# Unread TensorE products in the first and last stretches of a transformer layer kernel

## The chip, the cores and the metric

The kernel runs on one core of a Trainium2 chip. The metric is the device time of one execution in microseconds (us); of several executions the median counts.

## What is computed

One layer over 32 batches of 512 tokens with 256 channels, all in float32: attention with 16 heads of 16 channels, rotary positions and an ALiBi bias, and then a feed-forward part, each behind a layer norm and with a residual.

```python
qkv = (x @ qkv_w.T).reshape(B, N, 3, H, D).transpose(2, 0, 3, 1, 4)
q, k, v = (qkv[0], qkv[1], qkv[2])
q = q * cos + _rotate_half(q) * sin
k = k * cos + _rotate_half(k) * sin
attn = jnp.einsum('bhqd,bhkd->bhqk', q, k) * SCALE
attn = attn + alibi[None]
w = jax.nn.softmax(attn, axis=-1)
out = jnp.einsum('bhqk,bhkd->bhqd', w, v)
...
x = x + _L0_attn_ref(_layernorm(x), ...)
x = x + _L0_ffn_ref(_layernorm(x), ...)
```

## The kernel before

Work is laid out in **slots**, one for each of the 512 heads (32 batches of 16), from slot -21 to slot 523. In slot n TensorE computes three things for three different heads: the **scores** of head n (`max_scores`, L477), from which VectorE takes the row maxima (L716); the **transposed scores** of head n - 11 (`exp_scores`, L487; `T_LAG` is 11), to which VectorE adds the bias of the diagonal (L726) and of which ScalarE takes the exponentials (L979); and the weighted values of head n - 12 (`weighted_values`, L500). So slots 0 to 10 have scores alone, slots 11 to 511 have both, and slots 512 to 522 have transposed scores alone. Each of the two kinds comes in four pieces of 128 rows by 512 columns, two in each half of a slot. Between them stand quarters of the projections (`project_qk` L441, `linear` L454), transposes of tokens (L428) and of maxima (L510), at half slots that tables of numbers give (`QK`, `V`, `PROJ`, `FFN`, `XT`, `X2T`).

The operands of the scores lie in `at`. A head has 64 of the 128 partitions, the lower half for an even head and the upper half for an odd one, and the heads come in groups of eight: head 0 and head 8 each wait for the copies of their group into `at` (semaphore `stacked`, copies L1193, which GpSimd's sums L1148 to L1155 feed).

PSUM is laid out in banks of 512 float32. `ps_s` has two banks for scores and `ps_t` four for transposed scores. The scores of heads 0 to 10 are put into `ps_t` too, which nobody else uses yet (`scores_bank`), so that TensorE can be four pieces ahead of VectorE there; from head 11 on they go to `ps_s`. Each engine takes its own instructions in the order of the program. The waits that matter here stand in `max_scores` (piece k waits until VectorE has done k - 3 pieces, or from head 11 on k - 1) and in `exp_scores` (head 0 waits for the copies of the turned maxima into `at`, L926, semaphore `max_placed`).

`keep_busy(count)` (L549) is there before the change: products of the identity and a piece of the weights that nobody reads, in the last stretch behind the last head only. Each one stands in the trace as two pairs of weight load and matmul, for its data is float32.

Of the kernel before, what the change touches and what calls it, by code (L numbers as in the profile page):

```python
# [11 lines left out]
P = 128  # L12
NB, N, C = 32, 512, 256
H, D = 16, 16
T = N // P
# [3 lines left out]
NH = NB * H  # L19
# [21 lines left out]
T_LAG, PV_LAG = 11, 12  # L41
# [84 lines left out]
def layer(nc, x, qkv_w, proj_w, proj_b, slopes, w, wb, v_r, c_r, consts, out):  # L126
    ctx = ExitStack()
    with ctx:
        def sb(name, shape, dt=F32):
            return ctx.enter_context(nc.sbuf_tensor(name, shape, dt))  # L130

        def ps(name, shape, dt=F32):
            return ctx.enter_context(nc.psum_tensor(name, shape, dt))

        def sem(name):
            return ctx.enter_context(nc.semaphore(name))


        ident = sb("ident", [P, P])
# [5 lines left out]
        wqkv_t = sb("wqkv_t", [P, KC, 3 * C])  # L145
# [47 lines left out]
        ps_s = ps("ps_s", [P, 2, N])  # L193
# [40 lines left out]
        max_done = sem("max_done")  # L234
# [109 lines left out]
        def half_at(slot, begin):  # L344

            hb, off = divmod(slot - begin, 8)
            return hb if off == 0 and 0 <= hb < 2 * NB else None
# [37 lines left out]
        def scores_bank(n, t):  # L385

            return ps_t[:, t, :] if n < T_LAG else ps_s[:, t % 2, :]

        def head_at(slot, begin):
            return slot - begin if 0 <= slot - begin < NH else None  # L390

        def operand(n, s):

            b, h = divmod(n, H)
            f, i, r = h // 8, h % 8 // 2, h % 2
            return at[r * HALF:(r + 1) * HALF, b % 2, f, i, s, :]
# [9 lines left out]
        def tensor_program():  # L406
            pe = nc.tensor

            def misc_bank(kind, b=0, u=0):
                if "misc" in emptied_by:  # L410
                    emptied, count = emptied_by["misc"]
                    pe.wait_ge(emptied, count)
                return bank_at(kind, b, u)
# [46 lines left out]
            def max_scores(n, t):  # L460
                k = T * n + t
                if t == 0 and n == 0:
                    pe.wait_ge(first_rows, 16 * 2)
                if t == 0 and n == 8:
                    pe.wait_ge(second_rows, 16 * 2)
                if t == 0 and n == H:
                    pe.wait_ge(other_rows, 16 * 4)
                if t == 0 and n % H == 0 and n >= 2 * H:
                    pe.wait_ge(max_cleared, 32 * (n // H - 1))
                if t == 0 and n % 8 == 0:  # L470
                    pe.wait_ge(stacked, 16 * PARTS * (n // 8 + 1))
                if n < T_LAG:
                    if k >= T:
                        pe.wait_ge(max_done, k - T + 1)
                elif n > T_LAG or t >= 2:
                    pe.wait_ge(max_done, k - 1)
                pe.matmul(scores_bank(n, t), operand(n, 0)[:, t * P:(t + 1) * P], operand(n, 1),  # L477
                          start=True, stop=True).then_inc(s_done, 1)

            def exp_scores(n, j):  # L480
                if n % 8 == 0 and j == 0:
                    pe.wait_ge(max_placed, 32 * (n // 8 + 1))
                if n == 0:
                    pe.wait_ge(max_done, T * (T_LAG - 1) + j + 1)
                elif j % 2 == 0:
                    pe.wait_ge(exp_done, 2 * n + j // 2 - 1)
                pe.matmul(ps_t[:, j, :], operand(n, 1)[:, j * P:(j + 1) * P], operand(n, 0),  # L487
                          start=True, stop=True).then_inc(t_done, 1)
# [24 lines left out]
            def turn_weights():  # L513

                pe.wait_ge(weights_loaded, 16 * len(weights))
                for kc in range(KC):
                    for a in range(6):
                        ins = pe.transpose(flat_t[:, (kc * 6 + a) * P:(kc * 6 + a + 1) * P],
                                           wq_nat[:, a, kc * P:(kc + 1) * P], ident[:, :])
                ins.then_inc(qkv_turned, 1)  # L520
# [9 lines left out]
            def finish_weights():  # L530

                pe.wait_ge(proj_ordered, 1)
                for kc in range(KC):
                    for a in range(2):
                        ins = pe.transpose(ps_s[:, kc, a * P:(a + 1) * P], proj_turn[:, a, kc, :], ident[:, :])
                ins.then_inc(weights_turned, 1)
                pe.wait_ge(prepared, 2)
                for kc in range(KC):
                    for a in range(2):
                        dst = flat_o[:, kc * C + a * P:kc * C + (a + 1) * P]  # L540
                        pe.matmul(dst, vc_t[:, kc * P:(kc + 1) * P], vc_t[:, C + a * P:C + (a + 1) * P],
                                  start=True, stop=False)
                        ins = pe.matmul(dst, w_nat[:, a, kc * P:(kc + 1) * P], ident[:, :], start=False, stop=True)
                ins.then_inc(prepared, 1)

            def keep_busy(count):

                for _ in range(count):
                    pe.matmul(ps_s[:, 1, :], ident[:, :], wqkv_t[:, 0, 0:N], start=True, stop=True)  # L549

            turn_weights()
            for slot in range(FIRST_SLOT, END_SLOT):
                n, nt, nv = head_at(slot, 0), head_at(slot, T_LAG), head_at(slot, PV_LAG)
                hb = half_at(slot, 8)
                if slot == -12:
                    pe.wait_ge(qkv_scaled, 1)
                if slot == -8:
                    finish_weights()
                if slot == -4:
                    pe.wait_ge(prepared, 5)  # L560
                    pe.wait_ge(act_weights, 1)
                for half in range(2):
                    now = 2 * slot + half
                    for t in (2 * half, 2 * half + 1):
                        if n is not None:
                            max_scores(n, t)
                        if nt is not None:
                            exp_scores(nt, t)
                    for u in range(2):
                        b, quarters = due(now, *V[u])  # L570
                        for quarter in quarters:
                            if quarter == 0:
                                bank = misc_bank("v", b, u)
                            linear(quarter, bank, "v", b, u, xt, wqkv_t[:, :, 2 * C:3 * C], xt_done, KC * (b + 1),
                                   v_staged)
                        b, quarters = due(now, *PROJ[u])
                        for quarter in quarters:
                            if quarter == 0:
                                bank = misc_bank("proj", b, u)
                            linear(quarter, bank, "proj", b, u, attn_t, proj_t, attn_done, KC * (b + 1), x1_done)  # L580
                        b, quarters = due(now, *FFN[u])
                        for quarter in quarters:
                            if quarter == 0:
                                bank = misc_bank("ffn", b, u)
                            linear(quarter, bank, "ffn", b, u, x2t, ffn_t, x2t_done, KC * (b + 1), y_done)
                    for c in range(4):
                        b, quarters = due(now, *QK[c])
                        for quarter in quarters:
                            if quarter == 0:
                                bank = misc_bank("qk")  # L590
                            project_qk(4 * b + c, quarter, bank)
                    for kc in range(KC):
                        b, quarters = due(now, XT[kc])
                        if b is not None:
                            turn_tokens("xt", b, kc, x_hat, xhat_done, b + 1, xt_done)
                            if b == 0:
                                turn_factors(kc)
                        b, quarters = due(now, X2T[kc])
                        if b is not None:
                            turn_tokens("x2t", b, kc, x_hat2, xhat_done2, b + 1, x2t_done)  # L600
                    if hb is not None and half == 1:
                        max_rows(hb)
                    if nv is not None:
                        weighted_values(nv, 2 * half)
                        weighted_values(nv, 2 * half + 1)
# [738 lines left out]
```

## Time and profile before

| | |
|---|---|
| median of 3 runs | 2073.22 us (2067.47 to 2078.94) |
| the profiled execution | 2063.88 us |
| its span in the trace | 2062.6 us |
| mean granted clock of TensorE | 0.992 of full speed |
| TensorE busy | 98% of the span |
| VectorE busy | 92% |
| ScalarE, GpSimd busy | 74%, 63% |

The profiled execution took 1.3 us more than its span, which goes from the first to the last instruction. The granted clock is 1.00 at 2.4 GHz and 0.50 at 1.2 GHz; a window's value is the mean over it. Window rows give for each engine the busy time in us, with the number of instructions in brackets, in the order TensorE matmuls (PE), TensorE weight loads (PEld), VectorE (DVE), ScalarE (ACT), GpSimd (POOL).

### The profile page before, as it was taken

The page shows a single profiled execution, that of the slowest core. Times are in us where ns is not written, and L with a number is a line of the kernel's source. Part 1 is how long each engine was busy: PE and PEld are TensorE (multiplying, and loading weights), DVE is VectorE, ACT ScalarE, POOL GpSimd, SP SyncE. Part 2 cuts the span into 40 slices and gives each one's busy share as a digit, 9 for nine tenths or more (in the row PEclk, how much of TensorE's full clock was granted, in tenths as well). Part 3 has the DMA queues.
Part 4 walks back from the last instruction along what each step waited for, and adds up shares of the span by engine and source line. Part 5 has one row for each costly group of instructions (what it writes and reads, how often), then busy time and mean ns, then how long its engine had stood idle before and what let it go on. Part 6 is the DMA issues. An engine that isn't in the chain of part 4 may idle for free.

```text
span 2062.6 us, 77965 instructions
## 1 busy us (share of the span) xinstructions
PE 2011.3 (98%) x31552; PEld 1143.4 (55%) x31552; DVE 1891.4 (92%) x5430; ACT 1523.3 (74%) x2548; POOL 1307.5 (63%) x1096
## 2 busy tenths in 40 slices
PE   5999999999999999999999999999999999999997
PEld 2455555555555555555555555555555555555554
DVE  5899999999999999999999999999999999999973
ACT  2477777787777787777777777777877778777663
POOL 5557666667666677766676766676766666766522
PEclk8999999999999999999999999999999999999999
DMA  4443443444343444334444344344344344443421
GB/s 145 118 116 105 118 118 110 120 134 120 111 112 112 123 127 126 109 113 120 110 128 129 106 118 121 106 125 136 101 126 117 108 118 136 111 119 104 109 65 38
DMA packets 177766, 236.55 MB, mean 115 GB/s; under 512 B 30349, under 2 KB 115709, under 8 KB 177405
## 3 DMA queue, kind: packets, MB, share of 16 engines
q1 hardware_dynamic: 164400, 226.33, 39.0%
q10 hardware_dynamic: 13004, 5.23, 1.0%
q8 instruction: 249, 4.08, 0.8%
q14 instruction: 113, 0.92, 0.1%
HBM read 53.48 MB, written 18.86 MB: 35 GB/s over the span
## 4 chain that ended last, share of the span: by engine, by line
PE 89%; DVE 4%; issue 2%; DMA 1%; ACT 1%; POOL 1%; SPq 0%; ACTq 0%; DVEq 0%; POOLq 0%
PE ps_s L477 29%; PE ps_o L500 21%; PE ps_misc L454 17%; PE ps_misc L441 13%; PE ps_misc L428 3%; PE ps_t L487 3%; DVE junk L716 2%; PE ps_misc L510 2%; DVE attn_t L742 1%; DMA at<-halves 1%; PE ps_t L477 0%; ACT pt L979 0%; DMA at<-turned 0%; DVE row_max L716 0%; DVE ps_t L726 0%
## 5 line engine op out<-in xcount | busy, mean ns | idle before, releaser
L716 DVE CUSTOM_DVE_ANT_1 junk<-ps_s,alibi 128x512 bf16<-128x512 f32 x1972 | 1284.0, 688 | 107.5 <-PE ps_s L477 83.7
L979 ACT ACTIVATE pt<-ps_t 128x1024 f32<-128x1024 f32 x1024 | 1048.9, 1025 | 411.1 <-DVE ps_t L726 403.0
L487 PE MATMUL ps_t<-at 64*128 64x512 f32 x2048 | 765.3, 453 | 8.4 <-ACT pt L979 4.3
L477 PE MATMUL ps_s<-at 64*128 64x512 f32 x2004 | 761.8, 457 | 2.9 <-DMA at<-halves 0.9
L500 PE MATMUL ps_o<-pt,v_one 128*17 128x128 f32 x16384 | 638.8, 273 | 0.2
L500 PEld LDWEIGHTS ps_o<-pt,v_one 128*17 128x17 f32 x16384 | 443.6, 98 | 193.5 <-issue 46.0
L726 DVE SCALAR_TENSOR_TENSOR ps_t<-behind,slope,ps_t 128x256 f32<-128x256 f32 x1024 | 492.1, 481 | 15.7 <-PE ps_t L487 15.6
L477 PEld LDWEIGHTS ps_s<-at 64*128 64x128 f32 x2004 | 334.4, 184 | 248.5 <-issue 117.3
L487 PEld LDWEIGHTS ps_t<-at 64*128 64x128 f32 x2048 | 339.4, 184 | 20.3 <-ACT pt L979 12.6
L1148 POOL TENSOR_TENSOR halves<-rope_a,swapped 128x512 fp32r<-128x512 f32 x126 | 159.6, 1288 | 250.8 <-DMA swapped<-rope_b 250.8
L441 PE MATMUL ps_misc<-xt,wqkv_t 128*32 128x256 f32 x4096 | 309.3, 392 | 3.2 <-DVE ps_o L779 1.1
L1127 POOL TENSOR_TENSOR rope_b<-raw,rope_sin 128x512 f32<-128x512 f32 x128 | 164.4, 1284 | 184.0 <-ACT raw L961 180.2
L441 PEld LDWEIGHTS ps_misc<-xt,wqkv_t 128*32 128x32 f32 x4096 | 92.0, 109 | 144.9 <-issue 81.8
L716 DVE DVE_READ_ACCUMULATOR2_ANT row_max<- 128x1 f32 x2048 | 169.6, 83 | 0.0
L1129 POOL TENSOR_TENSOR rope_a<-raw,rope_cos 128x512 f32<-128x512 f32 x128 | 164.2, 1283 | 0.0
L1155 POOL TENSOR_TENSOR halves<-rope_a,halves 128x512 fp32r<-128x512 f32 x126 | 159.8, 1292 | 0.0
L1151 POOL TENSOR_TENSOR rope_a<-rope_a,swapped 128x512 f32<-128x512 f32 x126 | 159.5, 1288 | 0.0
L454 PE MATMUL ps_misc<-wqkv_t,xt 128*32 128x256 f32 x2048 | 144.1, 388 | 0.7 <-ACT raw L961 0.7
L1091 POOL TENSOR_TENSOR max<-row_max,ones 128x32 fp32r<-128x32 f32 x64 | 15.4, 240 | 200.7 <-DVE row_max L716 200.7
L454 PE MATMUL ps_misc<-proj_t,attn_t 128*32 128x256 f32 x1984 | 132.8, 385 | 7.1 <-DVE attn_t L742 7.1
L454 PE MATMUL ps_misc<-ffn_t,x2t 128*32 128x256 f32 x1984 | 132.7, 385 | 0.5 <-DVE y L750 0.4
L961 ACT COPY raw<-ps_misc 128x512 f32<-128x512 f32 x128 | 74.7, 584 | 48.0 <-PE ps_misc L441 45.4
(116 smaller groups left out, 1705.1 us busy)
## 6 DMA issues: line engine op xcount, KB each, us to landing
at<-halves SPq DMA_DIRECT2D x192, 512.0 KB, 4.0
swapped<-rope_b SPq DMA_DIRECT2D x256, 128.0 KB, 2.5
x_in<-in_L_attn_x_dram SPq DMA_DIRECT2D x32, 512.0 KB, 5.7
num<-o_sb SPq DMA_DIRECT2D x512, 32.0 KB, 2.3
spread<-recip_dram SPq DMA_DIRECT2D x127, 128.0 KB
x_res<-in_L_attn_x_dram SPq DMA_DIRECT2D x31, 512.0 KB, 4.2
out_dram<-y SPq DMA_DIRECT2D x31, 512.0 KB, 3.2
at<-turned SPq DMA_DIRECT2D x60, 64.0 KB
```

What stands on the lines that cost most here:

```text
L441: ins = pe.matmul(bank[q * QUARTER:(q + 1) * QUARTER, columns], wqkv_t[:, kc, col:col + QUARTER], xt[:, kc, columns], start=(kc == 0), sto ...
L454: ins = pe.matmul(bank[q * QUARTER:(q + 1) * QUARTER, part * C:(part + 1) * C], src[:, kc, tok:tok + QUARTER], weight[:, kc, :], start=(kc ...
L477: pe.matmul(scores_bank(n, t), operand(n, 0)[:, t * P:(t + 1) * P], operand(n, 1), start=True, stop=True).then_inc(s_done, 1)
L487: pe.matmul(ps_t[:, j, :], operand(n, 1)[:, j * P:(j + 1) * P], operand(n, 0), start=True, stop=True).then_inc(t_done, 1)
L500: ins = pe.matmul(ps_o[32 * t:32 * t + D + 1, hh, :], v_one[:, b % 2, j, h, :], pt[:, h % 2, j, t * P:(t + 1) * P], start=(j == 0), stop=( ...
L716: dve.tensor_tensor_reduce(unused, scores_bank(n, t), table, 1.0, LOWEST, ALU.add, ALU.max, row_max[:, hb % 2, t, hh:hh + 1]).then_inc(max ...
L726: dve.scalar_tensor_tensor(out=blocks, in0=pattern, scalar=slope8[:, h:h + 1], in1=blocks, op0=ALU.mult, op1=ALU.add).then_inc(diag_done, 1)
L979: act.activation(pt[:, h % 2, 2 * pair:2 * pair + 2, :], ps_t[:, 2 * pair:2 * pair + 2, :], ACT.Exp).then_inc(exp_done, 1)
L1127: pool.tensor_tensor(rope_b[:, q_or_k, :], raw[:, :], rope_sin[:, :], ALU.mult) \
L1129: pool.tensor_tensor(rope_a[:, q_or_k, :], raw[:, :], rope_cos[:, :], ALU.mult) \
L1148: pool.tensor_tensor(halves[:, s, 0, :], rope_a[:, s, :], swapped[:, s, :], ALU.add) \
L1155: pool.tensor_tensor(halves[:, s, 1, :], rope_a[:, s, :], halves[:, s, 0, :].bitcast(F32), ALU.subtract).then_inc(low_done, 1)
```

## The change

Four pieces, all on TensorE. Nine unread float32 products are issued ahead of slot 0. In slots 0 to 10 each score is followed by an unread score, with the operands of the other head of the pair (`n ^ 1`, so the other 64 partitions) and into `ps_s`. In slot 11 the first score of head 11 gets a wait that it did not have (42 pieces done by VectorE), and five unread float32 products stand behind it, ahead of the first transposed score. In slots 513 to 522 each transposed score is followed by an unread score, after one wait for the last maximum. (`ps_s` is not in use there.) Nothing that is read is computed otherwise.

```diff
@@ max_scores
                 if n < T_LAG:
                     if k >= T:
                         pe.wait_ge(max_done, k - T + 1)
+                elif n == T_LAG and t == 0:
+                    pe.wait_ge(max_done, k - 2)
                 elif n > T_LAG or t >= 2:
                     pe.wait_ge(max_done, k - 1)
@@ tensor_program
+            def unread_scores(n, t):
+
+                pe.matmul(ps_s[:, (n ^ 1) % 2, :], operand(n ^ 1, 0)[:, t * P:(t + 1) * P], operand(n ^ 1, 1),
+                          start=True, stop=True)
+
+            def unread_products(count):
+
+                for _ in range(count):
+                    pe.matmul(ps_s[:, 1, :], ident[:, :], wqkv_t[:, 0, 0:N], start=True, stop=True)
...
+                if slot == 0:
+                    unread_products(9)
...
                         if n is not None:
                             max_scores(n, t)
+                            if n < T_LAG:
+                                unread_scores(n, t)
+                        if slot == T_LAG and t == 0:
+                            unread_products(5)
                         if nt is not None:
                             exp_scores(nt, t)
+                            if slot > NH:
+                                if slot == NH + 1 and t == 0:
+                                    pe.wait_ge(max_done, T * NH)
+                                unread_scores(nt, t)
```

The line numbers of the kernel after are two higher for what was there: scores L479, transposed scores L489, weighted values L502; the unread scores are L555 and the unread products L561. TensorE's matmuls from the last projection quarter ahead of slot 0 through the first half of slot 0 and on, before:

```order
L441 MATMUL ps_misc<-xt,wqkv_t 32x256 x12
L477 MATMUL ps_t<-at 128x512 x2
L441 MATMUL ps_misc<-xt,wqkv_t 32x256 x4
L477 MATMUL ps_t<-at 128x512 x4
L454 MATMUL ps_misc<-wqkv_t,xt 32x256 x8
```

The same place now:

```order
L441 MATMUL ps_misc<-xt,wqkv_t 32x256 x12
L561 MATMUL ps_s<-wqkv_t,ident 128x512 x9
L479 MATMUL ps_t<-at 128x512
L555 MATMUL ps_s<-at 128x512
L479 MATMUL ps_t<-at 128x512
L555 MATMUL ps_s<-at 128x512
L441 MATMUL ps_misc<-xt,wqkv_t 32x256 x4
```

The products stand between the last quarter and the first score, and each score has an unread one behind it.

TensorE at the border of slots 10 and 11, where head 0's transposed scores (to `ps_t`) begin beside head 11's scores (to `ps_s`), before:

```order
L510 MATMUL ps_misc<-ident,max 16x128 x4
L477 MATMUL ps_t<-at 128x512 x8
L477 MATMUL ps_s<-at 128x512
L487 MATMUL ps_t<-at 128x512
L477 MATMUL ps_s<-at 128x512
```

The same place now, from the last unread score of slot 10:

```order
L555 MATMUL ps_s<-at 128x512
L479 MATMUL ps_s<-at 128x512
L561 MATMUL ps_s<-wqkv_t,ident 128x512 x5
L489 MATMUL ps_t<-at 128x512
L479 MATMUL ps_s<-at 128x512
```

The five products came between head 11's first score and head 0's first transposed one.

## Rows read from the trace of the kernel before

**Rows 1.** The page, its head and part 1: span, busy us, share, instructions.
```profile
span 2062.6 us, 77965 instructions
...
PE 2011.3 (98%) x31552; PEld 1143.4 (55%) x31552; DVE 1891.4 (92%) x5430; ACT 1523.3 (74%) x2548; POOL 1307.5 (63%) x1096
```

**Rows 2.** Windows by stage: length, each engine's busy us, clock, DMA share, GB/s.
```profile
51.00:72.00 21.00, 18.39 (x109) 7.68 (x109) 21.00 (x69) 2.95 (x5) 12.98 (x12) 1.00 0.61 167
72.00:84.00 12.00, 9.44 (x81) 4.73 (x83) 7.15 (x22) 7.19 (x20) 7.43 (x6) 0.57 0.21 71
1994.00:2040.00 46.00, 38.19 (x587) 20.60 (x584) 16.58 (x36) 30.61 (x47) 7.83 (x7) 1.00 0.13 32
```

**Rows 3.** Windows of 2 us, same columns, ahead of and behind the first score.
```profile
36.00:38.00 2.00, 0.00 (x0) 0.00 (x0) 1.68 (x3) 0.00 (x0) 0.15 (x1) 0.98 0.69 259
38.00:40.00 2.00, 0.00 (x0) 0.00 (x0) 0.00 (x0) 0.00 (x0) 2.00 (x2) 0.50 0.55 208
...
48.00:50.00 2.00, 2.00 (x20) 1.00 (x21) 1.60 (x6) 0.22 (x1) 0.12 (x1) 0.96 0.87 195
```

**Rows 4.** Timeline of the first scores: start, length, engine, line, [idle before <-releaser].
```profile
33.81 1.50 PE L441 MATMUL ps_misc<-xt,wqkv_t 128*32 128x256 f32 x24 [0.71 <-ACT v_one L918]
...
42.69 1.19 PE L477 MATMUL ps_t<-at 64*128 64x512 f32 x2 [7.38 <-DMA at<-halves]
43.59 0.69 DVE L716 CUSTOM_DVE_ANT_1 pt<-ps_t,alibi 128x512 bf16<-128x512 f32 x1 [5.91 <-issue]
43.81 1.08 PE L441 MATMUL ps_misc<-xt,wqkv_t 128*32 128x256 f32 x8
...
45.75 0.69 DVE L716 CUSTOM_DVE_ANT_1 pt<-ps_t,alibi 128x512 bf16<-128x512 f32 x1 [0.85 <-PE ps_t L477]
...
48.61 0.69 DVE L716 CUSTOM_DVE_ANT_1 pt<-ps_t,alibi 128x512 bf16<-128x512 f32 x1 [0.33 <-PE ps_t L477]
...
50.26 0.69 DVE L716 CUSTOM_DVE_ANT_1 pt<-ps_t,alibi 128x512 bf16<-128x512 f32 x1 [0.34 <-issue]
```

**Rows 5.** Timeline: single instructions of the fp32 products at the end.
```profile
2045.60 0.19 PEld L549 LDWEIGHTS ps_s<-wqkv_t,ident 128*128 128x128 f32 x1 [0.24 <-issue]
2046.03 0.19 PEld L549 LDWEIGHTS ps_s<-wqkv_t,ident 128*128 128x128 f32 x1 [0.24 <-issue]
```

**Rows 6.** Timeline: two scores, and the next two, a projection quarter between them.
```profile
57.94 0.73 PE L477 MATMUL ps_t<-at 64*128 64x512 f32 x2
...
59.17 0.73 PE L477 MATMUL ps_t<-at 64*128 64x512 f32 x2
```

**Rows 7.** Timeline and line L1193: the copy that head 8 waits for.
```profile
58.77 1.24 SPq L1193 DMA_DIRECT2D at<-halves  x2
...
64.20 0.73 PE L477 MATMUL ps_t<-at 64*128 64x512 f32 x2
...
DMA to landing us min/median/max: 3.1/3.1/4.3
```

**Rows 8.** Timeline around the first transposed score.
```profile
69.96 0.49 PE L477 MATMUL ps_s<-at 64*128 64x512 f32 x1
...
72.27 0.69 DVE L716 CUSTOM_DVE_ANT_1 junk<-ps_s,alibi 128x512 bf16<-128x512 f32 x1
...
74.27 0.79 PE L487 MATMUL ps_t<-at 64*128 64x512 f32 x1 [3.81 <-DMA at<-turned]
...
75.24 0.69 DVE L716 CUSTOM_DVE_ANT_1 junk<-ps_s,alibi 128x512 bf16<-128x512 f32 x1 [2.28 <-PE ps_s L477]
...
82.41 1.07 PE L441 MATMUL ps_misc<-xt,wqkv_t 128*32 128x256 f32 x16
```

**Rows 9.** Timeline of TensorE later: scores beside transposed scores.
```profile
87.28 0.49 PE L477 MATMUL ps_s<-at 64*128 64x512 f32 x1
87.30 0.50 PE L487 MATMUL ps_t<-at 64*128 64x512 f32 x1
...
87.96 1.07 PE L454 MATMUL ps_misc<-wqkv_t,xt 128*32 128x256 f32 x16
```

## The prediction

> **What bounds the kernel now.** I read the page first: TensorE is busy in 98% of a span of 2062.6 us [rows 1]. So one expects that any product added to it costs time, and the question is whether these do. Then the windows by stage: between 51 and 72 us (slots 2 to 10, scores alone) VectorE is busy 21.00 of 21.00 us and TensorE 18.39, at clock 1.00; between 72 and 84 us both have holes and the clock is 0.57; between 1994 and 2040 us, where there are no more scores, TensorE is busy 38.19 of 46 us, and the clock is 1.00 all the same [rows 2]. The 2 us windows show how the clock is lost: TensorE does nothing from 35.3 us on, the clock is 0.98 at 36 to 38 and 0.50 at 38 to 40, and it is back only at 48 to 50 (0.96) [rows 3]. The timeline gives what TensorE waits for: 7.38 us for the copy of head 0's operands [rows 4], and 3.81 us for the copy of the turned maxima [rows 8]. The change can thus only give back what half clock costs at these two places; some 1,900 us between them and the end are untouched.
>
> **Nine products ahead of slot 0.** No row stands for them there, but the same product stands at the end: its two instructions follow each other by 0.43 us at full clock (2045.60, 2046.03) [rows 5]. Nine are 18 x 0.43 = 7.7 us. They start when the last projection quarter ahead of them has been issued, about 35.2 us (33.81 + 1.50, less the 0.1 by which the next one overlaps), and end at 42.95. The copy lands just ahead of 42.69 [rows 4]. So the first score starts 0.25 us late, but at full clock.
>
> The Trainium skill's page "TensorE: Matmul & The Clock Gate", section "Back-to-back issue gap", gives N/2.4 + 2.5 ns for a matmul of N columns at full clock, which would be 216 ns for 512 columns. By it the nine products would end at 39.1 us, leave 3.6 us idle ahead of the copy, and might lose the clock again; the trace has 430 ns for each of these float32 instructions, and I go by the trace.
>
> At half clock VectorE had its first piece at 43.59 and its ninth at 50.26; 36 pieces later, at 72.27 [rows 8], the distance had been 22.01/36 = 0.611 us. Eight pieces at that rate are 4.89 us, it took 6.67, so 1.78 us were lost, 1.52 of them in three holes (0.85, 0.33, 0.34) [rows 4]. Now the first piece starts at about 43.55: the score starts 0.25 us late but is about 0.3 us shorter (0.79 against 0.49, first matmuls in [rows 8]). The projections between are halved too, but the sixteen ahead of the ninth piece still leave a hole of about 0.3 us. So VectorE is 1.5 us early at the ninth piece.
>
> It can't keep all of that. Head 8's scores start at 64.20, in a row with what is ahead of them; their own copy is the second of two issued from 58.77 to 60.01, about 59.4, and took at most 4.3 us: it lands by 63.7 [rows 7]. That is 0.5 us of slack. The copy comes itself out of a chain (projection quarter, ScalarE, GpSimd, swap copies, GpSimd) whose first link, the eight matmuls at 43.81 that take 1.08 us at half clock [rows 4], would end 0.65 us earlier (start 43.6, and 0.57 us). So heads from 8 on move by 0.5 + 0.65, about 1.15 us at most.
>
> **44 unread scores in slots 0 to 10.** They take no time if they run beside the scores. The row for that is a neighbour's: from head 11 on a score and a transposed score, of an even and an odd head, start 0.02 us apart, and four of them need 0.68 us to the next product (87.28 to 87.96) [rows 9]. Two scores alone and a quarter of 0.57 us take 1.23 (57.94 to 59.17), so the two scores 0.66 [rows 6]. The price is 0.02 us a half slot, 22 x 0.02 = 0.44 us, and VectorE's 0.611 x 2 = 1.22 hides all but perhaps 0.1. Bounds: nothing below, and above a full serial place of 0.33 us for each one (half of 0.66). I take 0.1, because the pair is the same shape on the same halves of the array. Sum at the end of slot 10: 1.05 us early.
>
> **Wait and five products in slot 11.** Head 11's first score ran at 69.96 without a wait [rows 8]. Now it waits for 42 pieces; VectorE ends those two pieces ahead of 72.27, at 71.05, less the 1.05 gained, so 70.0. Behind it: all of TensorE's queue. The score takes 0.35 us of issue, the products 10 x 0.43 = 4.3, and the first transposed score starts at 74.7. The copy it needed would now land at about 74.2 less 1.05 = 73.1. So the train of products is 1.6 us longer than the wait it fills, and the transposed score stands 0.4 us behind the 74.27 of before. VectorE, which then needs head 11's second score from behind it, idles: that is the wait that takes the place of the DMA's.
>
> From there the clock pays. Before, 74.27 to 82.41 is 8.14 us for slot 11 and half of slot 12 [rows 8], at 0.50 up to about 82. Step by step at full clock: first score to VectorE 0.65 instead of 0.97 (75.24 - 74.27); two pieces, a diagonal, two pieces (VectorE's and ScalarE's own time, the same as before) to the last pair; two pairs of slot 12 at 0.34 less 0.79 each; sixteen projection matmuls 0.9 less than their 1.07 x 2; sixteen of the weighted values 0.4 less; a pair 0.4 less. I get 5.8 us, 2.3 saved. Net of the 0.4 that is 1.9 us early, and TensorE is the bound from then on, so it is kept.
>
> **40 unread scores in slots 513 to 522.** Same pair, same 0.02 us, 20 half slots: 0.4 us, of which half lies in TensorE's idle 7.8 us [rows 2]. The clock there is 1.00 already, so nothing comes back. The wait for the last maximum is met. Cost 0.2.
>
> **Sum.** -1.9 + 0.2 = -1.7 us. The profiled execution (2063.88 us, span 2062.6 and 1.3 around it) would take 2062.2. The median of the runs is 9.3 us above that execution, so I put the time at 2073.2 - 1.7 = 2071.5.
>
> **Rivals.**
> *The trains are too long* (0.15). If the copy for head 8 doesn't move, VectorE is only 0.5 us early at slot 11, the transposed score starts at 75.3, 1.0 late, and the saving of 2.3 less 0.2 leaves 1.1; if head 0's products also run longer than 0.43 apiece, nothing is left. For it: both trains end behind their copies by my own working. Time 2072 to 2074.
> *The unread scores don't overlap* (0.05), the case on the other side. Then 44 x 0.33 = 14.5 us go into 29.6 us in which TensorE has hardly 4 free (18.39 of 21 busy), so 10 to 11 are added there, and 40 x 0.33 = 13 at the end, less 7.8 idle, 5 more: with the 1.7 gained, 2087. It is slower by 0.5% from 0.14 us on for each of the 84. Against it: the starts 0.02 us apart.
> *They overlap in part* (0.06): 0.05 us each, 4 us in all, 2075.
> *Other executions lose the clock where this one doesn't* (0.08). The runs lie between 2067 and 2079, the profiled one at 2063.88, and something must make the difference. Candidate: the last stretch, where TensorE is 83% busy, or slots 5 to 10. If the unread scores hold the clock there, all executions come to this one's time: 2062 to 2066. The Trainium skill's page "TensorE: Matmul & The Clock Gate", section "What's actually happening", says that the gate's watch does not begin with the kernel, so where the clock turns can vary between executions; no row of one execution shows this. Against it: the clock is 1.00 in all windows of both stretches.
> *Forecast, 1 to 3 us faster* (0.66).
>
> **Range and chances.** The runs before spread over 11.5 us, about 0.5%, which is also about what a measurement here can tell from no change (10.4 us). The forecast with that spread is 2065.7 to 2077.3; down to the fourth case and up to the third it becomes 2063 to 2078. Faster by over 0.5% needs the best end of the fourth case: 0.05. Slower needs the second: 0.05. The rest, 0.90, is within 0.5%.
>
> **What would show it.** The clock of the windows from 36 to 50 and 72 to 84 us near 1.00; the unread products 0.43 us apart, the first score at about 42.95; an unread score starting within 0.05 us of its score; no VectorE hole between the first and eighth piece; the first transposed score at about 74.7, waiting for TensorE's own products and not for a copy; the span 1 to 3 us shorter. I am wrong if an unread score moves the next score, if the clock falls inside a train of products, or if the runs' spread changes.

## Result and the profile after

| | before | after |
|---|---|---|
| median | 2070.58 us (10 runs, 2063.70 to 2078.94) | 2062.82 us (10 runs, 2060.84 to 2065.81) |
| ratio | | 0.9957, 95% interval 0.9944 to 0.9970 |
| profiled execution | 2063.88 us, span 2062.6, clock 0.992 | 2064.41 us, span 2063.1, clock 0.997 |

The kernel became 7.8 us faster (6.2 to 11.6 by the interval), and its runs lie within 5 us where they lay within 15. The two profiled executions show none of it: the one after has the longer span by 0.5 us. The one before was at the fast end of its runs, the one after at the slow end. Its mean clock is 0.005 higher all the same: part of what came back lies between 36 and 43 us, where TensorE had nothing to do before but wait, so a mean clock says little across two different kernels.

The page after, its head and part 1, beside [rows 1]:

```profile
span 2063.1 us, 78189 instructions
...
PE 2022.0 (98%) x31664; PEld 1149.0 (56%) x31664; DVE 1892.5 (92%) x5430; ACT 1523.1 (74%) x2548; POOL 1307.1 (63%) x1096
```

TensorE is busy 11 us longer. The windows after, those of [rows 3] first and then those of [rows 2]:

```profile
36.00:38.00 2.00, 2.00 (x5) 0.86 (x5) 2.00 (x5) 0.00 (x0) 0.00 (x0) 1.00 0.31 119
38.00:40.00 2.00, 2.00 (x6) 0.95 (x5) 0.43 (x1) 0.00 (x0) 1.40 (x2) 1.00 0.56 207
48.00:50.00 2.00, 2.00 (x24) 0.93 (x16) 1.89 (x7) 0.59 (x1) 0.28 (x1) 1.00 0.85 188
51.00:72.00 21.00, 18.53 (x140) 7.95 (x141) 20.36 (x67) 2.95 (x5) 13.01 (x12) 0.99 0.58 158
72.00:84.00 12.00, 11.04 (x55) 4.86 (x56) 5.34 (x17) 6.74 (x19) 7.43 (x6) 0.78 0.30 80
1994.00:2040.00 46.00, 39.66 (x646) 21.55 (x644) 17.84 (x39) 31.54 (x48) 7.84 (x7) 1.00 0.13 31
```

The clock is now 1.00 where it was 0.50 at 38 us. Between 72 and 84 us it is 0.78, not near 1.00. From 1994 to 2040 us it was 1.00 and still is, with TensorE busy 1.5 us longer.

The timeline of the first scores (beside [rows 4]; L479 and L555 are scores and unread scores, L561 products, L738 VectorE's pieces):

```profile
35.80 7.99 PE L561 MATMUL ps_s<-wqkv_t,ident 128*128 128x512 f32 x18
...
43.73 0.50 PE L479 MATMUL ps_t<-at 64*128 64x512 f32 x1
43.73 0.50 PE L555 MATMUL ps_s<-at 64*128 64x512 f32 x1
...
44.37 0.69 DVE L738 CUSTOM_DVE_ANT_1 pt<-ps_t,alibi 128x512 bf16<-128x512 f32 x1 [5.94 <-issue]
...
48.65 0.69 DVE L738 CUSTOM_DVE_ANT_1 pt<-ps_t,alibi 128x512 bf16<-128x512 f32 x1
...
49.46 0.69 DVE L738 CUSTOM_DVE_ANT_1 pt<-ps_t,alibi 128x512 bf16<-128x512 f32 x1
```

The eighteen instructions are 0.44 us apart and end where the first score starts. The unread score starts with its score, and it does not move the next one: from one pair to the next, with a projection quarter between them, it is 1.23 us with unread scores (below) as it was without ([rows 6]).

```profile
57.15 0.49 PE L479 MATMUL ps_t<-at 64*128 64x512 f32 x1
...
58.38 0.49 PE L479 MATMUL ps_t<-at 64*128 64x512 f32 x1
```

VectorE has no hole up to the eighth piece and 0.2 us ahead of the ninth: nine pieces start within 5.09 us, before 6.67.

Around the first transposed score, beside [rows 8]:

```profile
71.24 0.50 PE L479 MATMUL ps_s<-at 64*128 64x512 f32 x1 [0.73 <-DVE row_max L738]
71.67 6.25 PE L561 MATMUL ps_s<-wqkv_t,ident 128*128 128x512 f32 x10
...
74.38 0.34 PEld L561 LDWEIGHTS ps_s<-wqkv_t,ident 128*128 128x128 f32 x1 [0.52 <-issue]
75.19 0.19 PEld L561 LDWEIGHTS ps_s<-wqkv_t,ident 128*128 128x128 f32 x1 [0.47 <-issue]
75.62 0.19 PEld L561 LDWEIGHTS ps_s<-wqkv_t,ident 128*128 128x128 f32 x1 [0.24 <-issue]
...
77.86 0.50 PE L489 MATMUL ps_t<-at 64*128 64x512 f32 x1
...
78.53 0.69 DVE L738 CUSTOM_DVE_ANT_1 junk<-ps_s,alibi 128x512 bf16<-128x512 f32 x1 [5.51 <-PE ps_s L479]
```

The train takes 6.25 us, not 4.3: the weight loads at 74.38 and 75.19 are still 0.8 us apart, those at 75.19 and 75.62 are 0.43. The clock fell right at the start of the train, and the first transposed score starts at 77.86 where it was 74.27. VectorE waited 5.5 us.

### The profile page after: what moved, and what is told of

It reads as the page before. It is cut to its first block, busy times and chain, and to the rows that moved or that the text cites. A ratio compares the mean times of both kernels' runs of the same rounds, so it can differ in the third digit from the quotient of the medians.

```text
span 2063.1 us, 78189 instructions
## 1 busy us (share of the span) xinstructions
PE 2022.0 (98%) x31664; PEld 1149.0 (56%) x31664; DVE 1892.5 (92%) x5430; ACT 1523.1 (74%) x2548; POOL 1307.1 (63%) x1096
## 4 chain that ended last, share of the span: by engine, by line
PE 89%; DVE 4%; issue 2%; ACT 1%; POOL 0%; DMA 0%; SPq 0%; DVEq 0%; POOLq 0%
PE ps_s L479 30%; PE ps_o L502 21%; PE ps_misc L454 17%; PE ps_misc L441 13%; PE ps_misc L428 3%; PE ps_t L489 3%; DVE junk L738 2%; PE ps_misc L512 2%; DVE attn_t L764 1%; ACT pt L1001 0%; DVE ps_t L748 0%; DVE row_max L738 0%; PE ps_t L678 0%; PE ps_t L638 0%; PE ps_s L551 0%
## 5 line engine op out<-in xcount | busy, mean ns | idle before, releaser
L738 DVE CUSTOM_DVE_ANT_1 junk<-ps_s,alibi 128x512 bf16<-128x512 f32 x1972 | 1283.6, 688 | 108.7 <-PE ps_s L479 85.8
L489 PE MATMUL ps_t<-at 64*128 64x512 f32 x2048 | 763.8, 452 | 4.6 <-ACT pt L1001 4.3
L479 PE MATMUL ps_s<-at 64*128 64x512 f32 x2004 | 760.1, 456 | 3.5 <-DVE row_max L738 2.7
L502 PE MATMUL ps_o<-pt,v_one 128*17 128x128 f32 x16384 | 638.8, 273 | 0.2
L502 PEld LDWEIGHTS ps_o<-pt,v_one 128*17 128x17 f32 x16384 | 443.6, 98 | 193.4 <-issue 45.9
L479 PEld LDWEIGHTS ps_s<-at 64*128 64x128 f32 x2004 | 334.1, 184 | 249.0 <-issue 117.1
L489 PEld LDWEIGHTS ps_t<-at 64*128 64x128 f32 x2048 | 338.9, 184 | 16.7 <-ACT pt L1001 12.5
L738 DVE DVE_READ_ACCUMULATOR2_ANT row_max<- 128x1 f32 x2048 | 169.1, 83 | 0.0
L983 ACT COPY raw<-ps_misc 128x512 f32<-128x512 f32 x128 | 74.7, 584 | 46.5 <-PE ps_misc L441 43.9
```

What stands on the lines that cost most here:

```text
L502: ins = pe.matmul(ps_o[32 * t:32 * t + D + 1, hh, :], v_one[:, b % 2, j, h, :], pt[:, h % 2, j, t * P:(t + 1) * P], start=(j == 0), stop=( ...
L738: dve.tensor_tensor_reduce(unused, scores_bank(n, t), table, 1.0, LOWEST, ALU.add, ALU.max, row_max[:, hb % 2, t, hh:hh + 1]).then_inc(max ...
```

## Experiments

Each experiment was timed beside runs of the kernel before on its chip. Four groups shared a chip: e1 to e4 (kernel before 2070.4 us), e5 to e8 (2067.8), e9 to e12 (2070.3), e13 and e14 (2069.4). So ratios are compared across groups, times within one. A figure used below is the **rest**: from the start of the last score (slot 511) to the end of the span. It is 2062.6 - 1993.7 = 68.9 us in the first profile of the kernel before.

### e1: the kernel before once more

No edit.

> The kernel before, once more, for the spread of its executions and a second profile of it. Theory A (the gain is clock that other executions of the kernel before lose and the profiled one did not): its executions lie 3 to 15 us above 2063, their mean granted clock is below 0.992, and the two go together, about 10 us for 0.005 of clock; a second profile shows a stretch at 1.2 GHz that the first one did not have. Theory B (the gain is time outside of TensorE's clock, a different wait or a copy): the clock is 0.992 in all of them, whatever their time.

2070.93 us (2060.99 to 2080.12, 12 runs), ratio 1.0002 (0.9980 to 1.0025), mean clocks from 0.979 to 0.994. Theory A, though not in every execution: the fastest, 2060.99 us, has 0.994. The profiled execution was the slowest, 2080.12 us, clock 0.979. Its windows:

```profile
51.00:72.00 21.00, 20.44 (x90) 7.83 (x89) 15.24 (x49) 2.29 (x4) 10.43 (x10) 0.64 0.52 150
72.00:90.00 18.00, 16.68 (x105) 7.79 (x104) 14.12 (x44) 8.30 (x22) 9.93 (x8) 0.56 0.30 91
...
2014.00:2022.00 8.00, 7.24 (x120) 3.86 (x117) 3.03 (x6) 5.05 (x10) 0.00 (x0) 1.00 0.11 19
2022.00:2036.00 14.00, 13.45 (x111) 6.23 (x111) 2.94 (x6) 10.27 (x21) 7.33 (x5) 0.54 0.06 11
2036.00:2050.00 14.00, 13.61 (x148) 7.24 (x150) 2.94 (x6) 5.07 (x6) 0.00 (x0) 0.61 0.02 5
```

The clock, 1.00 from 51 to 72 us in the first profile, is 0.64 here, and VectorE, busy 21.00 us there, is busy 15.24. At the end, where the first profile has 1.00 up to 2040 us, it is 0.54 and 0.61. The timeline of TensorE at that place (transposed scores L487, weighted values L500):

```profile
2018.65 0.73 PE L487 MATMUL ps_t<-at 64*128 64x512 f32 x2
2019.31 0.63 PE L500 MATMUL ps_o<-pt,v_one 128*17 128x128 f32 x16
2020.55 0.73 PE L487 MATMUL ps_t<-at 64*128 64x512 f32 x2 [0.61 <-ACT pt L979]
...
2022.26 0.73 PE L487 MATMUL ps_t<-at 64*128 64x512 f32 x2 [0.41 <-ACT pt L979]
...
2024.15 1.22 PE L487 MATMUL ps_t<-at 64*128 64x512 f32 x2 [0.29 <-ACT pt L979]
2025.29 1.06 PE L500 MATMUL ps_o<-pt,v_one 128*17 128x128 f32 x16
```

TensorE had waited for ScalarE by 0.61 and 0.41 us a half slot, and then a pair takes 1.22 us instead of 0.73 and the weighted values 1.06 instead of 0.63. The rest is 78.9 us, 10.0 more; the other 6.2 of the 16.2 us between the two spans were lost ahead of it, for the last score starts at 1999.87 us instead of 1993.70. Over 113 executions of the kernel before, those of the first three groups, time and mean clock have a correlation of -0.94, 1.2 us for each 0.001; the 23 with a clock above 0.9915 took 2060.4 to 2064.9 us, the 8 up to 0.9825 took 2075.8 to 2080.1.

### e2, e3: the change without its end, and its end alone

```diff
-                            if slot > NH:
-                                if slot == NH + 1 and t == 0:
-                                    pe.wait_ge(max_done, T * NH)
-                                unread_scores(nt, t)
```

> The unread scores of slots 513 to 522 are left out, the rest of the change stays. Theory A1 (the clock is lost in the first 90 us): as the kernel after, ratio 0.996, 2061 to 2066 us. Theory A2 (the clock is lost in the last stretch): as the kernel before, ratio 0.999 to 1.000, spread of over 10 us.

e3 keeps these four lines and drops the others: the nine and five products, the unread scores of slots 0 to 10, and the wait.

> Only the unread scores of slots 513 to 522. Theory A1: ratio 1.000, spread as before. Theory A2: ratio 0.996 to 0.997, executions within 5 us, mean clock above that of the kernel before only in that stretch. My prediction had this piece at +0.2 us.

e2: 2071.47 us (2069.76 to 2075.59), ratio 1.0006 (0.9990 to 1.0023). e3: 2065.88 us (2061.78 to 2071.29), ratio 0.9979 (0.9961 to 0.9998). Theory A2: nothing measurable is gained without the end. But e3 gains half or more of what the whole change does (0.21% for 0.43 and, in e9, 0.30), and its runs lie within 9.5 us, not the 5 expected. The windows of e2 over its end:

```profile
2014.00:2018.00 4.00, 2.91 (x37) 1.58 (x38) 0.98 (x2) 4.00 (x14) 0.00 (x0) 1.00 0.02 4
2018.00:2022.00 4.00, 3.67 (x37) 1.83 (x36) 0.98 (x2) 4.00 (x10) 1.46 (x3) 0.59 0.00 0
2022.00:2036.00 14.00, 14.00 (x108) 6.76 (x111) 3.23 (x7) 6.77 (x9) 5.87 (x3) 0.50 0.07 13
```

TensorE is busy 2.91 of 4 us from 2014 to 2018, and the clock falls in the next window. Its rest is 77.6 us. The windows of e3, at the front and at the end:

```profile
51.00:72.00 21.00, 18.87 (x110) 7.89 (x109) 21.00 (x71) 2.94 (x5) 12.95 (x12) 0.94 0.60 167
72.00:84.00 12.00, 8.78 (x67) 4.29 (x71) 6.74 (x20) 6.73 (x19) 7.43 (x6) 0.54 0.20 63
2014.00:2022.00 8.00, 5.62 (x84) 2.89 (x84) 1.96 (x4) 8.00 (x22) 1.22 (x2) 1.00 0.01 2
2022.00:2036.00 14.00, 13.29 (x228) 7.53 (x228) 4.41 (x9) 8.95 (x11) 6.13 (x3) 1.00 0.08 15
```

Lost in front, kept at the end; the rest is 66.7 us, and the execution took 2061.78.

### e4: the nine products alone

> Only the nine unread products ahead of slot 0. My prediction's sum gives -1.2 us (ratio 0.9994). Theory A1 with the loss at the first score: ratio 0.997 to 0.998 and a narrower spread; with the loss later, or Theory A2: ratio 0.999 to 1.000 and the spread of before.

2068.57 us (2065.47 to 2073.56), ratio 0.9992 (0.9973 to 1.0012): the interval holds all three readings. In its profile the clock is 1.00 from 32 to 54 us and 0.50 from 56 to 84, so in this execution the nine products held the clock only as far as their own stretch. The rest is 73.9 us, with the clock at 0.50 from 2022 to 2040.

### e5 to e7: without the five, without the nine, without both

> The change without the five products of slot 11 (its wait stays). In the profile of the kernel after the train took 6.25 us and the clock fell inside it, so that the first transposed score started at 77.9 us. If the train is a loss: 1 to 3 us below the kernel after, 2060 to 2062 us. If it holds the clock in other executions: 1 to 3 us above, 2064 to 2066, with a wider spread. My prediction's own terms (train 1.6 us too long, 2.3 saved) give +0.7 us.

> The change without the nine products ahead of slot 0. My prediction's term: 1.05 us are lost again, 2064. If a clock lost ahead of the first score stays lost through the score slots in some executions, as the stretch from 56 to 86 us of the second profile of the kernel before: 2 to 4 us above the kernel after, and a wider spread.

> Only the unread scores, first and last; neither train of products. If the trains are worth something together, above both e5 and e6: 2065 to 2067. If the unread scores of slots 0 to 10 do the work of the first stretch: as the kernel after, 2062 to 2064. As e3 (2065.9) if neither holds the clock there.

| left out | median, runs | ratio |
|---|---|---|
| e5: five products | 2061.79 (2058.90 to 2065.72) | 0.9975 (0.9964 to 0.9986) |
| e6: nine products | 2064.84 (2061.54 to 2067.85) | 0.9989 (0.9976 to 1.0003) |
| e7: both | 2065.61 (2064.02 to 2069.99) | 0.9988 (0.9974 to 1.0002) |

On one chip, with no train of five, the nine products are worth 3.8 us in the medians (e5 against e7; ten of e5's twelve executions are faster than the fastest of e7), and the five seem worth 0.8 beside none (e6 against e7), which the runs can't tell from nothing. In e6's and e7's profiles the clock is 0.50 around 42 to 46 us, in e5's it is not. e5's time is the one forecast for "the train is a loss", but its chip was a faster one, and its ratio, 0.9975, is not below those of the kernel after on two other chips (0.9957 and, in e9, 0.9970). So that five products are worse than none isn't shown; e9 and e10 compare five with three.

### e8, e12: which of the unread scores at the end

e8 has them in slots 517 to 519 alone:

```diff
-                            if slot > NH:
-                                if slot == NH + 1 and t == 0:
+                            if NH + 5 <= slot <= NH + 7:
+                                if slot == NH + 5 and t == 0:
```

> The change with unread scores at the end in slots 517 to 519 alone (12 of 40), where TensorE waits for ScalarE and is busy 5.60 of 8 us. If the clock is lost there and only there, as the profiles of e1, e2 and e4 have it at 2018 to 2022 us: as the kernel after, 2062 to 2065 us, clock 1.00 from 1994 to 2038. If the whole stretch needs them: back to 2068 to 2072, as e2.

2064.62 us (2063.74 to 2068.76), ratio 0.9990 (0.9974 to 1.0006), rest 69.9 us, clock 1.00 from 1994 to 2038. Its ratio can't be told from 1, but no execution took over 2068.8 us, where the kernel before took up to 2079.25 on that chip. e12 has them in the seven other slots:

```diff
-                            if slot > NH:
+                            if slot > NH and not NH + 5 <= slot <= NH + 7:
```

> The reverse of e8: unread scores at the end in the seven other slots (28 of 40), not in slots 517 to 519, where TensorE waits for ScalarE. If the place decides: the clock falls near 2018 to 2022 us, and the time is that of e2, 2069 to 2073 us. If the number of products decides: as the kernel after, 2062 to 2064.

2063.49 us (2061.60 to 2068.23), ratio 0.9966 (0.9952 to 0.9980), rest 68.4 us, clock 1.00 there too; the kernel after on that chip took 2063.87 (e9). My reading that only the ScalarE-bound slots matter is refuted: in these profiles either set holds the clock by itself.

### e9, e10: the kernel after again, and a shorter train

```diff
-                            unread_products(5)
+                            unread_products(3)
```

> The kernel after once more, on the chip of the next three: 2061 to 2066 us, mean clock 0.996 to 0.998, ratio 0.995 to 0.998.

> Three products in slot 11 instead of five, 2.6 us at full clock, which end ahead of the copy. If the train is too long (e5, without it, took 2061.8 us): 0.5 to 1.5 us below the kernel after, and the first transposed score waits for the copy again. If its length is what holds the clock: as e5 or above, with the clock at 0.50 behind 73 us in the profile.

e9: 2063.87 us (2061.24 to 2067.34, 12 runs), ratio 0.9970 (0.9957 to 0.9984). e10: 2060.78 us (2058.46 to 2064.41, 8 runs), ratio 0.9951 (0.9934 to 0.9968), the lowest of all kernels: its median is 3.1 us under e9's, twice what I expected at most. Six of its eight executions are faster than e9's fastest, though the intervals of the two ratios overlap from 0.9957 to 0.9968. Around the train, e9:

```profile
71.20 4.56 PE L561 MATMUL ps_s<-wqkv_t,ident 128*128 128x512 f32 x10
75.69 0.50 PE L489 MATMUL ps_t<-at 64*128 64x512 f32 x1
```

and e10:

```profile
70.12 0.49 PE L479 MATMUL ps_s<-at 64*128 64x512 f32 x1 [0.72 <-DVE row_max L738]
70.54 2.84 PE L561 MATMUL ps_s<-wqkv_t,ident 128*128 128x512 f32 x6
...
73.50 0.18 PEld L489 LDWEIGHTS ps_t<-at 64*128 64x128 f32 x1 [0.94 <-DMA at<-turned]
73.50 0.50 PE L489 MATMUL ps_t<-at 64*128 64x512 f32 x1
...
77.04 1.07 PE L441 MATMUL ps_misc<-xt,wqkv_t 128*32 128x256 f32 x16
...
79.14 1.07 PE L441 MATMUL ps_misc<-xt,wqkv_t 128*32 128x256 f32 x16
```

With the clock held, five products take 4.56 us and the first transposed score starts at 75.69; three take 2.84, and it starts at 73.50, when the copy has landed: its weight load had waited for it, as expected. The next sixteen projection matmuls take 1.07 us in e10. Its windows:

```profile
51.00:72.00 21.00, 18.92 (x139) 7.93 (x138) 20.64 (x68) 2.95 (x5) 12.68 (x12) 1.00 0.63 172
72.00:84.00 12.00, 10.92 (x140) 5.45 (x138) 8.84 (x26) 9.38 (x22) 9.53 (x8) 1.00 0.25 87
```

This is the one profile with 1.00 from 51 to 84 us.

### e11: without the unread scores of slots 0 to 10

```diff
-                            if n < T_LAG:
-                                unread_scores(n, t)
```

> The change without the 44 unread scores of slots 0 to 10; both trains and the end stay. If they hold the clock there (it was 0.50 from 56 to 86 us in the second profile of the kernel before and in e4's): 2 to 4 us above the kernel after, mean clock 0.992 to 0.996. If they do nothing: as the kernel after. If they cost time (my prediction: 0.1 us), below it.

2066.98 us (2063.35 to 2076.26), ratio 0.9988 (0.9971 to 1.0004); 3.1 us above e9 on the same chip: six of its twelve executions are slower than e9's slowest, though the intervals of the ratios overlap from 0.9971 to 0.9984. The windows of its profile in front (2072.41 us, one of the slower executions):

```profile
51.00:72.00 21.00, 20.96 (x94) 8.52 (x95) 15.06 (x48) 2.17 (x4) 10.42 (x10) 0.54 0.52 151
72.00:84.00 12.00, 11.57 (x22) 5.17 (x21) 6.90 (x22) 3.46 (x14) 8.16 (x7) 0.53 0.32 92
```

VectorE is busy 15.06 of the first 21 us, as in e1 (15.24). The first transposed score starts at 85.6 us. Over 51 to 72 us the clock is 0.95 or more in all eleven profiles of kernels with these 44; in the five without them (before, e1, e3, e4, e11) it is 1.00, 0.64, 0.94, 0.59 and 0.54. So they are not only free: they keep the clock where VectorE is the bound and TensorE has gaps.

### e13, e14: two other fronts without the unread scores of the end

> The kernel of e2 (no unread scores at the end) with three products in slot 11 instead of five. If the clock at the end is lost by what this kernel does there, whatever came before: all executions 2068 to 2073, 3 us below e2. If it depends on when the end is reached: two groups of executions, some near 2060 and some near 2069, or all near 2061.

e13 is e2 with `unread_products(3)`. e14 has only the unread scores of slots 0 to 10, and the wait in slot 11.

> Only the unread scores of slots 0 to 10 (and the wait of slot 11); no train, nothing at the end. If the first stretch's spread is what spreads the end: 2062 to 2075 in more than one group. If not: as e2, 2069 to 2076, one group.

e13: 2069.74 us (2061.25 to 2075.18), ratio 1.0001 (0.9983 to 1.0020), clocks from 0.989 to 0.998. e14: 2071.29 us (2060.71 to 2074.82), ratio 0.9999 (0.9980 to 1.0018). The executions of e13 are spread from 2061 to 2075; e14 has two near 2061 and ten from 2068 on. The end is the same in e2, e13 and e14, so what stands there does not alone make the single group of e2; whether the front is the reason isn't shown. Both profiles are ones with the loss: rest 76.4 and 77.0 us. That of e14 can be laid beside the first profile of the kernel before. Both kernels have the same instructions in the last stretch, and the last score starts at 1993.69 us in e14 and at 1993.70 before. Before:

```profile
2014.00:2018.00 4.00, 2.61 (x37) 1.32 (x37) 0.98 (x2) 4.00 (x12) 0.00 (x0) 1.00 0.00 0
2018.00:2022.00 4.00, 2.99 (x38) 1.56 (x38) 0.98 (x2) 4.00 (x11) 1.22 (x2) 1.00 0.00 0
```

and e14:

```profile
2014.00:2018.00 4.00, 2.62 (x37) 1.33 (x37) 0.98 (x2) 4.00 (x12) 0.00 (x0) 1.00 0.02 4
2018.00:2022.00 4.00, 3.75 (x37) 1.80 (x38) 0.98 (x2) 4.00 (x11) 1.22 (x2) 0.62 0.00 0
```

The same work at the same time, with TensorE busy 2.6 of 4 us, and one execution keeps the clock while the other loses it. So neither the place in the program, nor the time since its start, nor the busy share decides it alone; what does stays open.

## Why the prediction was wrong

I forecast 2071.5 us (-1.7) within 2063 to 2078; it became 2062.82, just below the range, and 7.8 below the median of before. The direction was right, the size 4.6 times too small. Of the 8.7 us between forecast and result, 2.6 are the median of before itself, 2073.22 us of three runs and 2070.58 of ten.

- **The step that failed** is "The clock there is 1.00 already, so nothing comes back ... Cost 0.2", for the unread scores of slots 513 to 522. It was true of the one execution that I had, whose rest is 68.9 us. In the five profiles of kernels without these products that lost the clock there (e1, e2, e4, e13, e14) the rest is 73.9 to 78.9 us, and in the ten profiles with them (after, e3, e5 to e12) it is 66.7 to 70.2, with the clock at 1.00 up to 2036 us at least. Alone this piece takes 0.21% off (e3), 4.4 us, and most of the gain hangs on it: without it the ratio is 1.0006 (e2). The wait for the last maximum that stands ahead of these unread scores was met, as forecast: in the profile after, the first transposed score of slot 513 starts at 1999.94 us, straight behind the weighted values. They cost nothing that shows, for the rest is 68.0 us there. No run has that wait without them.
- **The sum was made against an execution that was not typical.** I noted that its 2063.88 us lay 9.3 below the median and moved the sum over as it stood. The gap was the effect: it is what the other executions lose to the clock. The case that said so ("Other executions lose the clock where this one doesn't") had the mechanism, both places (the last stretch, slots 5 to 10) and the time, 2062 to 2066, and I gave it 0.08, because one profile showed 1.00 there. The range began at 2063, above the 2062 of this case. The Trainium skill's page "TensorE: Matmul & The Clock Gate", section "What's actually happening", says that the gate's watch does not start with the kernel; the trace agrees as far as it goes, with the clock at 1.00 in one execution and 0.62 in another over the same work from 2018 to 2022 us (before and e14), but it does not show the reason.
- **Nine products:** right. 7.93 us for 7.7, first score straight behind them. By the 216 ns that the Trainium skill's page "TensorE: Matmul & The Clock Gate", section "Back-to-back issue gap", gives for a matmul of 512 columns they would have taken 3.9; the trace after has 440 ns for these float32 instructions, so the measurement decides.
- **VectorE's holes:** right. 1.6 us of the 1.78 are gone. In this execution the start-up ran 0.6 us later (last projection at 34.37 for 33.81), which hid part of it.
- **"Sum at the end of slot 10: 1.05 us early":** reached in one profile only. VectorE's first piece of head 11 started at 72.27 before and starts at 71.20 in e10, at 71.85 in e9 and at 72.33 in the first profile after. In that profile the scores of head 8 started only at 64.26, and VectorE had a hole of 0.64 us ahead of 64.86 (0.51 in e9, 0.26 in e10). The profile names nothing that ended this wait; the copies for that group, issued by 59.5 and 4.7 us on their way at most (4.3 before), fit it.
- **Unread scores run beside the scores:** right, both start at 43.73. Their worth was missed: my term was a cost of 0.1 us, and leaving them out costs 3.1 in the medians (e11 against e9).
- **Train of five:** half right. It is too long, as said: with the clock held it takes 4.56 us and the transposed score starts at 75.7 (e9), for 74.7 forecast. But it does not always hold the clock: in the first profile after it took 6.25, the transposed score started at 77.86, and the clock over 72 to 84 us is 0.78 where I wrote "near 1.00". Three products do better (e10).
- **The kept gain of 2.3 us from slot 11 on:** in e10, sixteen matmuls at 77.04 and the next sixteen at 79.14, for 78.59 and 82.41 before: from the first transposed score 5.64 us for 8.14, so 2.5. With the 0.8 by which that score is early it is 3.3, and the last score of e10 starts 3.5 us earlier (1990.21 for 1993.70), so it is kept. Right in size, but the two profiles of the kernel after have it only in part: the clock falls again near 82 us, and from 79 in e9.

Two of the three signs of being wrong that I had named came: the clock fell inside a train of products, and the spread of the runs changed, from 15 us to 5. The second points at the case that I had given 0.08.

Of the chances, "same" at 0.90 was for within 0.5%; the ratio 0.9957 is in it, with an interval across its edge.

## What to carry to other kernels

Before a sum is made against one profiled execution, compare it with the spread of the runs: a profile at the fast end shows little of what the others lose, and a change can gain there and leave the profile as it was. The fastest execution of the kernel before (2060.4 us of 113) is as fast as the fastest of the kernel after (2060.8): this change takes away the slow ones. Where TensorE waits often for another engine, a clock of 1.00 in one trace is no proof for the next, and work that runs beside other work on the idle half of the array can hold it at no visible price. A train of filler ahead of a wait should end before the wait does: in slot 11 three products beat five by 3 us in the medians here (ratios to the kernel before 0.9951 and 0.9970, whose intervals overlap a little).

## What the runs showed of the hardware

The granted clock of one kernel differs between its executions: means of 0.979 to 0.995 for the kernel before, worth 20 us. It fell to 1.2 GHz not only where TensorE stood still, but in e2 also behind a stretch in which it was busy 2.91 of 4 us, and in e14 behind one with 2.62 of 4 us that the kernel before passed at 1.00 with 2.61. In e1 it stayed at 1.2 GHz from 58 to 86 us although TensorE was busy nearly all the time (20.44 of the 21 us from 51 to 72), VectorE waiting for it. A score and its unread score, on different halves of the 128 rows, started within 0.01 us of each other in the profile after, but for one pair 0.03 apart, and the unread one added nothing to the start of the next product (1.23 us from pair to pair, with and without).
